# A scan and mixture-of-experts kernel on one core: an expert's four units laid out anew

## The diff under test

Each expert's work keeps its four units but is divided among them in another way. The hidden blocks of the first matrix go one, two, one, none into units 0 to 3; GELU ends unit 2; the first half of the second matrix goes into unit 3, the second half into unit 0 of the next expert. VectorE's accumulations follow in units 0 and 1 instead of 3 and 0. The weights' loads move accordingly: the first matrix is reloaded in unit 2, the second in unit 0. SiLU of z goes from unit 6 to 5, the input pieces from units 11, 12, 15, 16 to 11, 12, 14, 15, SiLU of u and the projection behind it from 18, 19 to 17, 18. The dt pieces go from units 2, 7, 10, 14, 15, 22, 26, 30 to 1, 3, 9, 13, 15, 21, 25, 29, and the top-2 choice with what hangs on it to half a unit or a unit later. What is left out of the diff are the same moves for the pass after the loop and for the order of the bank uses there.

```diff
--- before.py
+++ after.py
@@ -54,17 +54,20 @@
 
 GATED_AT, LAG = 2, 2
 OUT_AT, Z_AT = (2, 3), (3, 4)
-LN2_AT, YBAR_AT, T_AT, LOGITS_AT, TOP_AT, COMB_AT, ACC_AT, CT_AT, B2_AT = 4, 6, 7, 8, 9, 10, 10, 11, 12
-ZSILU_AT = 6
+LN2_AT, YBAR_AT, T_AT, LOGITS_AT, TOP_AT, COMB_AT, ACC_AT, CT_AT, B2_AT = 4, 6, 7, 8, 9, 11, 11, 12, 13
+ZSILU_AT = 5
 FFN_AT = 8
-LN_AT, XLN_AT, HN_AT = 0, 3, 10
-X_AT = (11, 12, 15, 16)
-LOAD_AT = 15
-SILU_AT, XP_AT = 18, 19
-DT_AT = {2: (1, 0), 7: (1, 1), 10: (2, 0), 14: (2, 1), 15: (3, 0), 22: (3, 1), 26: (0, 0), 30: (0, 1)}
+FIRST = {0: (0,), 1: (1, 2), 2: (3,), 3: ()}
+GELU_STAGE = 2
+LN_AT, XLN_AT, HN_AT = 0, 4, 10
+X_AT = (11, 12, 14, 15)
+LOAD_AT = 16
+SILU_AT, XP_AT = 17, 18
+DT_AT = {1: (1, 0), 3: (1, 1), 9: (2, 0), 13: (2, 1), 15: (3, 0), 21: (3, 1), 25: (0, 0), 29: (0, 1)}
 SCAN0 = NG * UG
 NSUM0 = RING
 CARRIED = FFN_AT // UE
+TURN0 = CARRIED + 2
 KEPT0 = UNITS
 
 
@@ -79,10 +82,16 @@
     return (un - FFN_AT) // UE % E, un % UE
 
 
+def second(un):
+
+    e, s = ffn_stage(un)
+    return {0: ((e - 1) % E, 1), UE - 1: (e, 0)}.get(s)
+
+
 def ffn_uses(un):
 
     e, s = ffn_stage(un)
-    return [("w1", e, 2 * s + i) for i in range(2)] if s < 2 else [("w2", e, s - 2)]
+    return ([("w2", *second(un))] if second(un) else []) + [("w1", e, hb) for hb in FIRST[s]]
 
 
 def unit_uses(un):
...
@@ -453,31 +464,38 @@
                 ph.full(pe.matmul(ph.tile(("bt", un))[:, :], bsel[rows, ng, :], dbl[rows, k, :], start=True,
                                   stop=True), ("bt", un))
 
-            def ffn_pe(f, un, ph, g=g, at=()):
+            def first_pe(turn, e, hbs, ph, at=()):
+
+                for hb in hbs:
+                    name = (*at, "w1", e, hb)
+                    ph.wait_free(pe, name)
+                    pe.wait_ge(w1_in, 16 * turn)
+                    for k in range(KD):
+                        ins = pe.matmul(ph.tile(name)[:, :], w1b[:, k, tok(hb)], tT[:, k, :], start=(k == 0),
+                                        stop=(k == KD - 1))
+                    ph.full(ins, name)
+
+            def second_pe(turn, e, half, ph, g=g, at=()):
+
+                name = (*at, "w2", e, half)
+                ph.wait_free(pe, name)
+                pe.wait_ge(w2_in, 16 * turn)
+                pe.wait_ge(g_done, turn)
+                for i in range(2):
+                    for hb in range(HB):
+                        ins = pe.matmul(ph.tile(name)[:, i * DM:(i + 1) * DM], g[:, hb, tok(2 * half + i)],
+                                        w2b[:, hb * DM:(hb + 1) * DM], start=(hb == 0), stop=(hb == HB - 1))
+                ph.full(ins, name)
+
+            def ffn_pe(c, un, ph):
+
                 e, s = ffn_stage(un)
-                turn = E * f + e + CARRIED + 1
-                for name in ffn_uses(un):
-                    name = at + name
-                    ph.wait_free(pe, name)
-                    ps = ph.tile(name)
-                    if s < 2:
-                        hb = name[-1]
-
-                        pe.wait_ge(w1_in, 16 * turn)
-                        for k in range(KD):
-                            ins = pe.matmul(ps[:, :], w1b[:, k, tok(hb)], tT[:, k, :], start=(k == 0),
-                                            stop=(k == KD - 1))
-                        ph.full(ins, name)
-                    else:
-                        pe.wait_ge(w2_in, 16 * turn)
-                        pe.wait_ge(g_done, turn)
-                        for i in range(2):
-                            tb = 2 * name[-1] + i
-                            for hb in range(HB):
-                                ins = pe.matmul(ps[:, i * DM:(i + 1) * DM], g[:, hb, tok(tb)],
-                                                w2b[:, hb * DM:(hb + 1) * DM], start=(hb == 0),
-                                                stop=(hb == HB - 1))
-                        ph.full(ins, name)
+                turn = E * (c if un >= FFN_AT else c - 1) + e + TURN0
+                if s == 0:
+                    second_pe(turn - 1, (e - 1) % E, 1, ph)
+                if s == UE - 1:
+                    second_pe(turn, e, 0, ph)
+                first_pe(turn, e, FIRST[s], ph)
 
             def out_pe(p, halves, ph):
 
...
@@ -681,20 +698,24 @@
                     act.activation(dA[DA_BANK[i]][:, :], rep[:, un // UG % 2, jj, 0, :], ACT.Exp,
                                    scale=Asc[:, a:a + 1]).then_inc(dA_done, 1)
 
-            def ffn_act(un, ph, g=g, at=()):
+            def first_act(e, hbs, ph, g=g, at=()):
+
+                for hb in hbs:
+                    name = (*at, "w1", e, hb)
+                    ph.wait_full(act, name)
+                    ph.free(act.activation(g[:, hb, :], ph.tile(name)[:, :], ACT.Identity,
+                                           bias=b1[:, e, hb:hb + 1]), name)
+
+            def gelu_act(e, ph, g=g, at=()):
+
+                ph.wait_each_freed(act, [(*at, "w1", e, hb) for hb in range(HB)])
+                act.activation(g[:, :, :], g[:, :, :], ACT.Gelu).then_inc(g_done, 1)
+                act.preload_act_table_set(EXP_LN)
+
+            def ffn_act(un, ph):
 
                 e, s = ffn_stage(un)
-                if s < 2:
-                    for hb in (2 * s, 2 * s + 1):
-                        name = (*at, "w1", e, hb)
-                        ph.wait_full(act, name)
-                        ins = act.activation(g[:, hb, :], ph.tile(name)[:, :], ACT.Identity,
-                                             bias=b1[:, e, hb:hb + 1])
-                        ph.free(ins, name)
-                if s == 1:
-                    ph.wait_each_freed(act, [(*at, "w1", e, hb) for hb in range(HB)])
-                    act.activation(g[:, :, :], g[:, :, :], ACT.Gelu).then_inc(g_done, 1)
-                    act.preload_act_table_set(EXP_LN)
+                first_act(e, FIRST[s], ph)
 
             def t_act(ph):
                 for k in range(KD):
...
@@ -772,21 +793,27 @@
                             x_act(c + 1, 1 - k, b, ph, chain, *([ph.freed(("x", b - 2))] if b >= 2 else []))
                         if un == SILU_AT:
                             silu_act(1 - k, ph)
+                        if un % UE == GELU_STAGE:
+                            gelu_act(ffn_stage(un)[0], ph)
                         if un == XP_AT:
                             xp_act(1 - k, ph)
                     assert chain.n == ACT_STEPS, chain.n
             for un in range(UE):
                 ffn_act(un, post)
+                if un % UE == GELU_STAGE:
+                    gelu_act(ffn_stage(un)[0], post)
             ybar_act(NCH)
             for un in range(UE, FFN_AT):
                 ffn_act(un, post)
+                if un % UE == GELU_STAGE:
+                    gelu_act(ffn_stage(un)[0], post)
             t_act(post)
             gate_act(NCH)
             acc_act(NCH)
             ct_act(NCH, post)
             for e in range(E):
-                for s in range(2):
-                    ffn_act((FFN_AT + UE * e + s) % UNITS, post, g2[e % 2], ("last",))
+                first_act(e, range(HB), post, g2[e % 2], ("last",))
+                gelu_act(e, post, g2[e % 2], ("last",))
 
 
         @block.vector
@@ -855,23 +882,16 @@
                 chain.link(ins)
                 dve.tensor_tensor(zs[:, q, :], ybank[:, :], zs[:, q, :], ALU.mult).then_inc(yg_done, 1)
 
-            def ffn_dve(f, un, ph, at=(), last_ph=None):
-
-                e, s = ffn_stage(un)
-                if s < 2:
-                    return
-                turn = E * f + e + CARRIED
-                name, half = (*at, "w2", e, s - 2), s - 2
-                if (e, s) == (0, 2):
+            def second_dve(f, e, half, ph, at=()):
+
+                name = (*at, "w2", e, half)
+                if (e, half) == (0, 0):
                     dve.wait_ge(acc_ready, f + 1)
                     dve.wait_ge(comb_done, f + 1)
                 ph.wait_full(dve, name)
+                dve.wait_ge(acc_add, 2 * (E * f + e + CARRIED + 2) + half)
                 for i in range(2):
                     tb = 2 * half + i
-                    if e >= 1 and i == 0:
-                        dve.wait_ge(acc_add, 2 * turn + half + 1)
-                    elif e >= 1:
-                        (last_ph or ph).wait_freed(dve, (*at, "w2", e - 1, half))
                     ins = dve.scalar_tensor_tensor(acc[:, tb, :], ph.tile(name)[:, i * DM:(i + 1) * DM],
                                                    comb[:, tb, e:e + 1], acc[:, tb, :], ALU.mult, ALU.add)
                     if i == 0:
...
@@ -992,19 +1011,21 @@
                             ln2_dve(c, ph, chain)
                         if un - 1 in X_AT:
                             conv_dve(c + 1, 1 - k, X_AT.index(un - 1), ph, chain)
-                        f = c if un > FFN_AT else c - 1
-                        if un:
-                            ffn_dve(f, un - 1, ph, last_ph=loop_phase(c - 1) if un - 1 < UE else None)
```

(61 more changed lines are left out.)

## What the kernel has to compute

```python
h = layernorm(x)
xi, z = split(h @ in_proj_w.T)                 # 512 channels each
xi = silu(causal_conv1d(xi, conv_w, conv_b))   # 4 taps
for branch in (1, 2):
    dt, B, C = split(xi @ x_proj_w[branch].T)  # 16, 16, 16
    delta = softplus(dt @ dt_proj_w[branch].T + dt_bias)
    state = exp(delta * A) * state + delta * xi * B    # along the length
    y[branch] = sum_n(state * C) + D * xi
x = x + ((y[1] - y[2]) * silu(z)) @ out_proj_w.T
u = layernorm(x)
t = rmsnorm(u) * norm_weight                   # u is added back as well
w, idx = softmax(top2(t @ gate_w.T))           # 8 experts, 2 chosen per token
x = x + u + sum_e(combine_e * (gelu(t @ W1_e.T + b1_e) @ W2_e.T + b2_e))
```

## Baseline

| what | value |
| --- | --- |
| median of 3 runs | 4574.24 us |
| profiled execution, its own time | 4574.71 us |
| span of the profile | 4572.9 us |
| busy: TensorE, VectorE, ScalarE, GpSimd | 84%, 83%, 68%, 76% |
| granted TensorE clock, mean | 0.893 |
| VectorE scan, one (L847) | 1.265 us |
| VectorE product with B, one (L830) | 2.263 us |
| VectorE accumulation, one, two per half (L875) | 0.470 us |
| ScalarE copy of delta, one, in the unit after each dt piece (L661) | 0.58 us |

### One profiled run, no edit

The page is one execution under the profiler, slowest core; times in us unless marked ns, Lnnn a source line. Parts: engine busy times, 40 slices in busy tenths (PEclk is TensorE's granted clock), DMA queues, the critical chain, the costliest instruction groups (busy, mean ns, idle before and its releaser), DMA issues. The chain is left out here.

```text
span 4572.9 us, 54758 instructions
## 1 busy us (share of the span) xinstructions
PE 3856.5 (84%) x13450; PEld 1934.8 (42%) x13450; DVE 3776.8 (83%) x4143; ACT 3105.6 (68%) x4810; POOL 3487.4 (76%) x1644
## 2 busy tenths in 40 slices
PE   5888888978888887888889888888879888898877
PEld 2444343433444443444434444444434444343444
DVE  5898988989899897989889897998989898898810
ACT  4677766767777767767667777777667776766633
POOL 3788787978879787877879787797878888797800
PEclk7889988989899889888899888898888988998889
DMA  5354444535445453544445354454535445453411
GB/s 131 98 131 116 107 121 116 143 97 128 110 107 126 111 140 101 132 105 107 121 115 144 97 128 110 107 126 111 140 101 131 106 107 127 111 143 99 120 44 48
DMA packets 210634, 521.90 MB, mean 114 GB/s; under 512 B 45914, under 2 KB 73186, under 8 KB 210116
## 3 DMA queue, kind: packets, MB, share of 16 engines
q1 hardware_dynamic: 210244, 517.63, 44.4%
HBM read 235.26 MB, written 11.67 MB: 54 GB/s over the span
## 5 line engine op out<-in xcount | busy, mean ns | idle before, releaser
L1055 POOL TENSOR_TENSOR ring<-ring,BC 128x1024 f32<-128x1024 f32 x1024 | 2219.7, 2180 | 743.8 <-DVE ring L847 743.8
L847 DVE TENSOR_TENSOR_SCAN ring<-dA,h,ring 128x512 f32<-128x512 f32 x2048 | 2483.7, 1265 | 326.8 <-ACT dA L681 305.6
L681 ACT ACTIVATE dA<-rep,Asc 128x512 f32<-128x512 f32 x2051 | 1366.8, 687 | 869.4 <-DVE ring L847 822.2
L468 PE MATMUL bank<-tT,w1b 128*128 128x512 f32 x2208 | 1170.1, 675 | 203.6 <-DVE u L812 85.0
L477 PE MATMUL bank<-w2b,g 128*128 128x256 f32 x4288 | 1174.8, 436 | 185.7 <-ACT g L696 125.2
L1043 POOL TENSOR_TENSOR ring<-rep,BC 128x2048 f32<-128x2048 f32 x257 | 1165.3, 4534 | 73.0 <-DMA rep<-dd 54.0
L477 PEld LDWEIGHTS bank<-w2b,g 128*128 128x128 f32 x4288 | 929.9, 222 | 532.8 <-issue 366.8
L468 PEld LDWEIGHTS bank<-tT,w1b 128*128 128x128 f32 x2208 | 441.9, 212 | 909.1 <-issue 715.7
L443 PE MATMUL ybank<-ring,sel 128*32 128x512 f32 x4096 | 605.9, 640 | 98.5 <-DVE zs L856 62.1
L830 DVE TENSOR_TENSOR ring<-rep,bank 128x2048 f32<-128x2048 f32 x257 | 581.6, 2263 | 24.9 <-DMA rep<-dd 19.9
L691 ACT ACTIVATE g<-bank,b 128x512 f32<-128x512 f32 x536 | 354.2, 682 | 317.3 <-PE bank L468 315.9
(11 more groups left out here) (117 smaller groups left out, 2272.6 us busy)
## 6 DMA issues: line engine op xcount, KB each, us to landing
rep<-dd SPq DMA_DIRECT2D x2064, 128.0 KB, 2.3
w1b<-in_w SPq DMA_DIRECT2D x138, 512.0 KB, 4.1
w2b<-in_w SPq DMA_DIRECT2D x138, 512.0 KB, 3.5
BC<-bc_rows SPq DMA_DIRECT2D x268, 256.0 KB, 7.3
xln<-in_x SPq DMA_DIRECT2D x18, 512.0 KB, 5.3
out<-acc SPq DMA_DIRECT2D x18, 512.0 KB, 5.7
x<-in_x SPq DMA_DIRECT2D x17, 512.0 KB, 6.1
bc_rows<-dbl SPq DMA_DIRECT2D x17, 128.0 KB, 2.3
```

The source lines that it names most:

```text
L468: ins = pe.matmul(ps[:, :], w1b[:, k, tok(hb)], tT[:, k, :], start=(k == 0), stop=(k == KD - 1))
L681: act.activation(dA[DA_BANK[i]][:, :], rep[:, un // UG % 2, jj, 0, :], ACT.Exp, scale=Asc[:, a:a + 1]).then_inc(dA_done, 1)
L847: dve.tensor_tensor_scan(s, dA[DA_BANK[i]][:, :], s, h[:, k, i:i + 1], ALU.mult, ALU.add).then_inc(scan_done, 1)
L1055: pool.tensor_tensor(products(pu, 2 * half, 2), states(pu, 2 * half, 2), row, ALU.mult).then_inc(hc_done, 1)
```

## Timing with the edit

Slower: a run takes 5.0% more time than it did.

The changed kernel took 4800.54 us, median of 4 runs (4797.82 to 4806.88), against 4573.3 us (4570.34 to 4580.65) for the kernel before in the same comparison: ratio 1.0496, 95% interval 1.0478 to 1.0515. It is slower by 227 us.

A forecast was written before the change was run, and what follows sets the result against it. VectorE was taken to set the pace; its shorter waits were to give about 3 us a chunk, 48 us over 16 chunks, taken as 34 us after new waits: 4540 us, range 4470 to 4612 us.

The forecast's parts named there:

- VectorE sets the pace: Inside the loop: VectorE busy 83% of the span, waiting 19.2 us for decay factors and 11.4 us for input pieces per chunk.
- The step that failed first: ScalarE's GELU unit: one bias pass (0.69 us) fewer gives 0.1 to 0.6 us per GELU, about 2.5 us a chunk.
- The input pieces: Before the convolution: unit 16's piece, moved to 14, saves about 1.5 us; unit 12's costs up to 1.8 us more.
- The 1 us a chunk for more even work on VectorE: Accumulations (0.85 us) leave VectorE's fullest unit; this may give 1 us more in waits of others.
- The way to the other side: TensorE's loaded first unit delays ScalarE and convolution at units 4 and 12; 2 us a chunk lost, 4606 us; slower: 0.28.

## Afterwards

### Why the prediction was wrong

It forecast 4540 us, faster; measured were 4800.5 us, 227 us more than before.

- That VectorE sets the pace and that its waits for decay factors and for the input pieces are the reserve was right. Its busy time did not change (3776.8 to 3783.3 us). Its waits for decay factors grew from 305.6 to 513.5 us, and with the accumulation's (188.6 to 249.6) and the convolution's (185.0 to 148.7) they have the size of the loss.
- The step that failed first: that each of eight GELUs would cost VectorE 0.1 to 0.6 us less, because one bias pass leaves GELU's unit, 2.5 us a chunk. Measured were 5.5 us a chunk more, 13.3 to 18.8. The step counted what ScalarE does in that stretch and not what VectorE has to do in it. Both layouts give VectorE a B product there (2.26 us), but the old one also gave it the two gating passes (the skip term and the product with z, 1.4 us) in four of eight experts. There the waits rose from 3.6 to 10.2 us a chunk, while those of the other four fell from 9.7 to 8.7. Two runs show the cover in single waits: with the gating moved out of that stretch in the kernel before, three waits rose by 1.0, 1.4 and 1.4 us; with it moved into the stretch in the changed kernel, the one wait that nothing else disturbed fell from 1.46 to 0.07 us. Three of the four experts rose by 1.2, 1.4 and 1.3 us from the old kernel to the new, the size of this cover. The fourth, with GELU in unit 2, rose by 2.7 us (0.6 to 3.3), more than the cover: there ScalarE also waits 2.3 us for the last hidden block, after TensorE has stood 3.7 us in front of the B row (its product that lays out a row of B for VectorE) for a bank that a bias pass had not freed. Such waits in front of the B row grew from 32.5 to 182.9 us in the whole run.
- The refitted pieces were taken as harmless. Two of them are half of the loss. The product for the second bias went to unit 13, ahead of two hidden blocks; with it behind them the kernel took 4741.9 us, 173 us more than the kernel before on that chip. SiLU of z went into unit 5, behind two bias passes; with that moved to unit 7 as well it took 4682.2 us, 101 us more than the kernel before. Together they are 126 of the 227 us (ratio 1.0496 to 1.0224). In the kernel before, SiLU of z stood in unit 6, which holds no bias pass, and VectorE had an accumulation (0.85 us) to do beside it: its wait was 1.6 us. In unit 5 ScalarE first waited 1.37 and 1.03 us for the two blocks, no accumulation lay beside it, and VectorE's wait was 4.2 us.
- The input pieces were expected to wait 1.5 us less at one place and up to 1.8 us more at another. The convolution's waits fell from 11.6 to 9.3 us a chunk, but not where the prediction had it. It let the piece of unit 16 go to unit 14; it went to 15, and the one of unit 15 to 14. The piece moved to unit 14 waits 0.2 us where it had waited 2.3; the last one, now in unit 15 behind GELU and the first half of the second matrix, waits 4.1 us where it had waited 1.6. The piece of unit 12, which was to cost up to 1.8 us more behind half a second matrix, got cheaper: 4.0 us before, 1.0 us after, since ScalarE, with one bias pass ahead of the piece instead of two, found block and piece ready, where it had waited 0.51, 1.03 and 0.95 us for TensorE. That the input pieces as a whole came out better is luck: neither the gain nor the loss came where the prediction had it.
- The 1 us a chunk for more even work on VectorE did not come; the accumulation, which hardly ever waited inside a chunk (0.3 us), waits 3.7 us in the new layout. The largest part is at the chunk's end, 2.2 us, where the last accumulation is not put off to the next unit and meets a second matrix that starts a unit later.
- The way to the other side was named as 4606 us by TensorE's loaded first unit. That mechanism is real: with two blocks there instead of one the waits in the second units went from 4.5 to 13.8 us a chunk and the kernel took 4888.8 us. In the change as made it is not the cause; those waits are 4.5 us, against 4.2 before.

The main cause of the measured outcome: VectorE stands 12.6 us a chunk longer, 200 us in all, for decay factors that queue on ScalarE behind GELU, SiLU of z and bias passes, because the new places put these where VectorE has less to do meanwhile or where their inputs from TensorE come late. About 126 us are tied by runs to two of the refitted pieces. Of the 101 us that are left with those two moved, the traces put 98 into the same kind of wait (25.5 against 19.3 us a chunk), nearly all of it behind GELU: 10.2 against 3.6 us a chunk in the four experts whose GELU the gating covered before, 8.6 against 9.7 in the other four. That part is read from the traces and from single waits; no run gave it back in time. All four runs that shortened the waits after GELU in the new layout (dt pieces in the first unit, two and two hidden blocks, both, and both with the second bias moved) ended slower than the same kernel without these moves. Putting the gating beside GELU in the new layout ended slower too, at 4929.0 us, because TensorE's state sum then held up two other waits. Why a layout with 6.2 us after GELU loses as much elsewhere was read but not isolated: GELU, the two halves of the second matrix, the next expert's blocks and their bias passes use one buffer `g`, and TensorE stood 125 us for GELU before, 324 us in the change and 466 us in the run with the dt pieces, the blocks and the second bias all moved. Whether a second buffer would cut that chain wasn't tried.

TensorE's clock alone does not carry the loss. Its mean granted clock was 0.893 before and 0.880 after the change. With the second bias and SiLU of z moved it was 0.899 and the kernel was still 101 us slower than before; with dt pieces and blocks moved it was 0.904, at 4827.9 us.

ScalarE's order is what turns one late block into late decay factors: with two hidden blocks of unit 13 late it was idle for 3.25 and 2.07 us in front of their bias passes, with decay work behind them. By the Trainium skill, "PSUM — Partial Sum Buffer", section "Engine vs sequencer instructions", the queues of ScalarE, VectorE and GpSimd are strictly first in, first out; the trace agrees.

### What to carry to other kernels

In this loop a long piece on one engine cost what the engine that waits for it had not got to do in that stretch: 1.4 us of gating beside GELU were worth 1.4 us of wait. Before a piece is moved, list for each unit the long piece and the cover beside it, and move them as a pair. Here every engine works through a fixed order, and a wait that was made shorter paid only where the next engine in the ring could use it: waits after GELU cut from 18.8 to 6.3 us a chunk left the kernel slower than the change. So read the waits by unit, after each single move, and not only their sum.

Small pieces that are "fitted in again" deserve the same count as the main move. Here two of them cost as much as the rest: about 126 of 227 us.

### What the runs showed of the hardware

TensorE's clock made late work later. After 2.79 us of waiting for GELU, half a second matrix took 6.48 us (start 2477.03), with a granted clock of 0.56 in 2477.1 to 2483.4 us; another half of the same size took 3.72 us at 1.00 (start 2577.49, directly behind other matmuls). The clock has two levels, 1.2 and 2.4 GHz: a mean of 0.56 is mostly the lower one, 1.00 the higher one throughout.

```profile
2477.03 6.48 PE L486 MATMUL bank<-w2b,g 128*128 128x256 f32 x16 [2.79 <-ACT g L712]
...
2571.18 5.38 PE L486 MATMUL bank<-w2b,g 128*128 128x256 f32 x16 [4.39 <-ACT g L712]
2576.49 1.07 PE L454 MATMUL ybank<-ring,sel 128*32 128x512 f32 x8
2577.49 3.72 PE L486 MATMUL bank<-w2b,g 128*128 128x256 f32 x16
```

The switch of ScalarE's tables costs here the load alone: 1.28 us, and GELU starts 0.02 us behind it (2567.83 + 1.28 to 2569.13). The Trainium skill, "ScalarE: Activation LUTs", section "What ACT_TABLE_LOAD costs", states 1283 ns for the load, which agrees, and a drain of about 1380 ns beside it, which the rows of this kernel do not show; the measurement decides.
